# Gated cross-attention and routed FFN on eight cores: context, x and output laid out by partition, other weights asked for after the context, maxima and keys of the first head pair reordered

## The chip, the cores and the metric

The kernel runs on the 8 cores of one Trainium2 chip, one batch element per core, with no exchange between them. The time is device microseconds of the slowest core; the median of 3 runs is 250.35 us (249.57 to 250.99).

## The reference

Per batch element: 256 queries, 1601 context rows, width 128, 16 heads of 64; an FFN with one shared and seven routed experts (hidden width 352), two of which count per row. All float32.

```python
# x: (8, 256, 128)  ctx_1024: (8, 1601, 128)
q = jnp.einsum('bsd,dhf->bshf', _layernorm(x), Wq) + bq
k = jnp.einsum('bsd,dhf->bshf', ctx_1024, Wk) + bk
v = jnp.einsum('bsd,dhf->bshf', ctx_1024, Wv) + bv
probs = softmax(einsum('bqhf,bkhf->bhqk', q / sqrt(64), k))
a = einsum('bqhf,hfd->bqd', einsum('bhqk,bkhf->bqhf', probs, v), Wo) + bo
x = x + tanh(g_xattn[0]) * a
y = _layernorm(x)
probs = sigmoid(y @ Wr * routing_bias); scores, idx = top_k(probs, 2)      # normalised to sum 1
x = x + tanh(g_ffn[0]) * (expert_shared(y) + sum_e weight_e * expert_e(y)) # silu(y wg) * (y wu) @ wd
```

The sums over context rows don't depend on the order of the rows, as long as keys and values agree on it.

## The kernel before

The program is written engine by engine, with semaphores by hand; each engine runs its instructions in the order in which they stand.

Front. SyncE issues (line 293 on) x, four groups of context rows (`CTX_GROUPS`: three of 4 x 128 rows, one of 65), the bias bv twice, the first quarter of Wv (`QUAD0`, 256 columns), the rest of Wq and Wk, the gates, the rest of Wv, Wo, bo and the router's arrays. In this order: x, group 0, bv, bv, group 1, group 2, Wv quarter, group 3, Wq rest, and so on. ScalarE issues the columns of Wq and Wk for the first head pair, bq and bk (lines 434 to 437). Matmuls take float32 operands as a rounded high part and a low part, three passes for a product (`split3`, line 899). GpSimd makes the two parts of the weights (`split_weight`, lines 348 and 350) in the order Wq pair, Wk pair, Wv quarter, rest of Wq, of Wk, of Wv. For the context TensorE transposes a group (`transpose_ctx`, line 925), ScalarE copies the high part (`context_hi`), VectorE subtracts for the low part (`context_lo`). Keys are made per head pair j and chunk c of 512 context rows (`keys(j, c)`; ScalarE `keys_hi`, VectorE `keys_lo`), queries per head pair (`queries(j)`), values per quarter q of the heads and group g of 256 rows (`values(q, g)`; ScalarE `copy_values`). Biases come in through one transpose (line 1056), which waits for all four bias transfers. x is normalised on VectorE and GpSimd and transposed by TensorE (line 1052), ahead of the biases and of context group 1.

First maxima. Before the scores of a head pair the kernel needs each row's maximum: `maxima(j, u)` makes plain scores for 256 context rows (unit u of 7) into two banks, `unit_maximum` (line 623, VectorE) reduces them, `row_maximum`, a transpose and `maximum_rows` turn them into a row. For j = 0 all seven units have to be through before the loop starts; the first unit of head pair 1 follows.

Loop. For each of 8 head pairs and 7 units: scores (lines 989 and 995; 989 is the first matmul of a unit and subtracts the maximum), exponentials on ScalarE, sums of probabilities on GpSimd, weighted values (line 1013), with the maxima, keys, values and queries of later head pairs in between. Then the second layer norm, a stretch of matmuls that only keep TensorE going (`KEEP_WARM`), routing and the eight experts.

PSUM. There are five banks of kind R (maxima, scores, transposes of context, x and biases) and two of kind W (keys, queries, values, ...). The list `FIRST` (line 92) and `bank_order` give each job its bank in turn; a job waits until the job that had its bank before is read (`r_for`, `w_for`). So `FIRST` has to agree with TensorE's order.

Of the kernel before, what the change touches and what calls it, by code (L numbers as in the profile page):

```python
# [11 lines left out]
P = 128  # L12
# [61 lines left out]
def small_jobs(j, u):  # L74
# [12 lines left out]
    if (j, u) == (1, 5):  # L87
# [1 line left out]
    return jobs  # L89


FIRST = [("ctx", 0), "xnT", "bias", ("ctx", 1), ("K", 0, 0), ("q", 0), ("ctx", 2), ("V", 0, 0), ("K", 0, 1),
# [3 lines left out]

# [27 lines left out]
def build(nc, x, ctx, g_xattn, g_ffn, Wq, bq, Wk, bk, Wv, bv, Wo, bo,  # L124
# [97 lines left out]
        sem(n) for n in ("gu_mm", "silu_done", "hid_done", "h_hi", "h_lo", "down_mm", "y_done", "stored"))  # L222
    yT_done, y_ps = sem("yT_done"), sem("y_ps")

    xv = x.rearrange("(t p) d -> p t d", p=P)
    ov = out.rearrange("(t p) d -> p t d", p=P)
    flat = lambda w: w.rearrange("d h f -> d (h f)")
    PAIR0, REST = slice(0, P), slice(P, H * DH)
    QUAD0, QUAD_REST = slice(0, QH * DH), slice(QH * DH, H * DH)
# [45 lines left out]
    @block.sync  # L275
    def _(sp):
        def load_ctx(g):
            t0, m = CTX_GROUPS[g]
            if g < 3:
                sp.dma_start(ctx_raw[:, t0:t0 + m, :], ctx[t0 * P:(t0 + m) * P, :].rearrange("(t p) d -> p t d", p=P)  # L280
                             ).then_inc(ctx_loaded[g], 16)
            else:
                sp.dma_start(ctx_raw[0:KLAST, t0, :], ctx[t0 * P:SK, :]).then_inc(ctx_loaded[g], 16)

        def load_expert(e):
            k = e % RAW
            g, u, d = (shared_gate, shared_up, shared_down) if e == 0 else (routed_gate[e - 1], routed_up[e - 1], routed_down[e - 1])
            sp.dma_start(w_raw[:, k, 0:HID], g).then_inc(we_loaded[k], 16)
            sp.dma_start(w_raw[:, k, HID:2 * HID], u).then_inc(we_loaded[k], 16)
            for t, (at, n) in enumerate(HT):  # L290
                sp.dma_start(w_raw[0:n, k, 2 * HID + t * D:2 * HID + (t + 1) * D], d[at:at + n, :]).then_inc(we_loaded[k], 16)

        sp.dma_start(x1[:, :, :], xv).then_inc(x_loaded, 16)
        load_ctx(0)
        for a in range(2):
            sp.dma_start(brow[2 * NP:2 * NP + H, a * DH:(a + 1) * DH], bv).then_inc(bias_loaded, 16)
        load_ctx(1)
        load_ctx(2)
        sp.dma_start(wv_raw[:, QUAD0], flat(Wv)[:, QUAD0]).then_inc(wv0_loaded, 16)
        load_ctx(3)  # L300
        sp.dma_start(wq_raw[:, REST], flat(Wq)[:, REST]).then_inc(wq_loaded, 16)
        sp.dma_start(wk_raw[:, REST], flat(Wk)[:, REST]).then_inc(wk_loaded, 16)
        for i, g in enumerate((g_xattn, g_ffn)):
            sp.dma_start(g_raw[:, i:i + 1], g.rearrange("(a n) -> a n", a=1).to_broadcast([P, 1])).then_inc(g_loaded, 16)
        sp.dma_start(wv_raw[:, QUAD_REST], flat(Wv)[:, QUAD_REST]).then_inc(wv_loaded, 16)
        for a in range(2):
            sp.dma_start(wo2[a * DH:(a + 1) * DH, :, :], Wo.rearrange("h f d -> f h d")).then_inc(wo_loaded, 16)
        sp.dma_start(bo_row[0:1, :], bo.rearrange("(a n) -> a n", a=1)).then_inc(bo_loaded, 16)
        sp.dma_start(wr_raw[:, 0:NR], Wr).then_inc(wr_loaded, 16)
        sp.dma_start(rb[:, 0:NR], routing_bias.rearrange("(a n) -> a n", a=1).to_broadcast([P, NR])).then_inc(wr_loaded, 16)  # L310

        sp.wait_ge(wq_split, 2)
        sp.wait_ge(wk_split, 2)
        sp.wait_ge(wv_split, 2)
        sp.wait_ge(ctx_ps, len(CTX_GROUPS))
        sp.wait_ge(crow_ps, 1)
        for e in range(NE):
            if e >= RAW:
                sp.wait_ge(we_lo, e - RAW + 1)
            load_expert(e)  # L320
        for t in range(QT):
            sp.wait_ge(y_done, QT * (NE - 1) + t + 1)
            sp.dma_start(ov[:, t, :], x1[:, t, :]).then_inc(stored, 16)
        sp.wait_ge(stored, 16 * QT)
# [108 lines left out]
    def _(act):  # L433
        act.dma_start(wq_raw[:, PAIR0], flat(Wq)[:, PAIR0]).then_inc(wq0_loaded, 16)
        act.dma_start(wk_raw[:, PAIR0], flat(Wk)[:, PAIR0]).then_inc(wk0_loaded, 16)
        act.dma_start(brow[0:NP, :], bq.rearrange("(j a) f -> j (a f)", a=2)).then_inc(bias_loaded, 16)
        act.dma_start(brow[NP:2 * NP, :], bk.rearrange("(j a) f -> j (a f)", a=2)).then_inc(bias_loaded, 16)

        def xnT_hi():
# [10 lines left out]
        def context_hi(g):  # L450
            t0, m = CTX_GROUPS[g]
            n = min(m * P, SK - t0 * P)
            act.wait_ge(ctx_ps, g + 1)
            act.activation(ctxT[:, 0, t0 * P:t0 * P + n], r_bank(("ctx", g))[:, 0:n], ACT.Copy).then_inc(ctx_hi, 1)
# [5 lines left out]
        def keys_hi(j, c):  # L460
            at, n = CHUNKS[c]
            act.wait_ge(k_ps, NC * j + c + 1)
            act.activation(kT[:, j % 2, 0, at:at + n], w_bank(("K", j, c))[:, 0:n], ACT.Identity, bias=bcol[:, BK + j:BK + j + 1]).then_inc(k_hi, 1)  # L463

        def copy_values(q, g):
            t0, m = V_GROUPS[g]
            n = KLAST if t0 == KT - 1 else P
            act.wait_ge(v_ps, V_AT[(q, g)] + 1)
            act.activation(vs[0:n, q % 2, t0:t0 + m, :, :].rearrange("p t a f -> p (t a f)"), w_bank(("V", q, g))[0:n, 0:m * QH * DH],  # L469
                           ACT.Copy).then_inc(v_copied, 1)  # L470
# [33 lines left out]
        keys_hi(0, 0)  # L504
        queries_hi(0)
        context_hi(2)
        copy_values(0, 0)
        keys_hi(0, 1)
        context_hi(3)
        copy_values(0, 1)  # L510
        keys_hi(0, 2)
        copy_values(0, 2)
        keys_hi(0, 3)
        copy_values(0, 3)
# [57 lines left out]
    def _(dve):  # L572
# [28 lines left out]
        def context_lo(g):  # L601
            t0, m = CTX_GROUPS[g]
            n = min(m * P, SK - t0 * P)
            dve.wait_ge(ctx_hi, g + 1)
            dve.tensor_tensor(ctxT[:, 1, t0 * P:t0 * P + n], r_bank(("ctx", g))[:, 0:n], ctxT[:, 0, t0 * P:t0 * P + n].bitcast(F32),
                              ALU.subtract).then_inc(ctx_lo, 1)
# [6 lines left out]
        def keys_lo(j, c):  # L613
            at, n = CHUNKS[c]
            dve.wait_ge(k_hi, NC * j + c + 1)
            dve.scalar_tensor_tensor(kT[:, j % 2, 1, at:at + n], w_bank(("K", j, c))[:, 0:n], bcol[:, BK + j:BK + j + 1],  # L616
                                     kT[:, j % 2, 0, at:at + n].bitcast(F32), ALU.add, ALU.subtract).then_inc(k_lo, 1)
# [83 lines left out]
        keys_lo(0, 0)  # L701
        queries_lo(0)
        context_lo(2)
        keys_lo(0, 1)
        context_lo(3)
        unit_maximum(0, 0)
        unit_maximum(0, 1)
        keys_lo(0, 2)
# [184 lines left out]
    def _(pe):  # L893
# [164 lines left out]
        keys(0, 0)  # L1058
        queries(0)
        transpose_ctx(2)  # L1060
        values(0, 0)
        keys(0, 1)
        transpose_ctx(3)
        maxima(0, 0)
        maxima(0, 1)
        values(0, 1)
        keys(0, 2)
        maxima(0, 2)
        values(0, 2)
        maxima(0, 3)  # L1070
        keys(0, 3)
        maxima(0, 4)
        values(0, 3)
# [142 lines left out]
```

## Time and profile before

| | us |
|---|---|
| median of 3 runs | 250.35 (249.57 to 250.99) |
| profiled execution, its time | 250.47 |
| its span, slowest core (core 0) | 248.5 |
| spans of all cores | 244.2 to 248.5 |
| TensorE busy, matmuls | 237.2 (95%) |
| VectorE busy | 174.0 (70%) |
| ScalarE busy | 129.2 (52%) |
| GpSimd busy | 128.8 (52%) |
| DMA | 11368 packets, 8.39 MB; 10960 of them under 2 KB |

The span runs from the first to the last instruction of a core. Busy time of TensorE is time with a matmul in its pipeline. In the profile PE is TensorE's matmuls and PEld its weight loads, DVE is VectorE, ACT ScalarE, POOL GpSimd, SP SyncE; a q behind the name is the engine's queue of instructions, where DMAs are issued. A tile with its arrow reads output <- input. The idle time in brackets is that just before the operation, with what ended it.

### The profile page before, as it was taken

What the parts mean: (1) busy time and instruction counts of PE and PEld (TensorE: products, weight loads), DVE (VectorE), ACT (ScalarE), POOL (GpSimd) and SP (SyncE); (2) the same over time, 40 slices, a digit from 0 to 9 for tenths busy, and PEclk for the clock granted to TensorE, in tenths of its full rate; (3) what the DMA queues carried; (4) which work ended last, traced back from release to release, by engine and by line L of the source; (5) the groups of instructions that cost most, each with busy time, mean ns of one, the idle gap of its engine ahead of it and who ended that gap; (6) DMA issues with size and microseconds to landing.
All of it is one profiled execution on the core that took longest, in us unless ns stands there. A gap on an engine that the chain in (4) does not pass through costs nothing.

```text
span 248.5 us, 5518 instructions; the slowest of 8 cores (244.2 to 248.5 us)
## 1 busy us (share of the span) xinstructions
PE 237.2 (95%) x2090; PEld 182.1 (73%) x2090; DVE 174.0 (70%) x340; ACT 129.2 (52%) x258; POOL 128.8 (52%) x92
## 2 busy tenths in 40 slices
PE   5888799999999999999999999999999998999995
PEld 5566677777876787677678776876676765899994
DVE  1539764567657695979597969887884256559875
ACT  2443465554455556646574566546624633066763
POOL 4398037699874747575755675577569400100000
PEclk9999999999999999999999999999999999799999
DMA  4993000000023002110220113000000000000000
GB/s 117 218 187 57 3 1 3 0 4 3 1 65 112 3 0 87 38 51 9 81 81 10 36 55 89 0 3 0 3 0 3 1 3 0 3 0 1 3 0 21
DMA packets 11368, 8.39 MB, mean 34 GB/s; under 512 B 1534, under 2 KB 10960, under 8 KB 11344
## 3 DMA queue, kind: packets, MB, share of 16 engines
q1 hardware_dynamic: 11024, 7.92, 12.6%
q8 instruction: 17, 0.28, 0.5%
q10 hardware_dynamic: 320, 0.14, 0.2%
q14 instruction: 7, 0.06, 0.1%
HBM read 7.92 MB, written 0.13 MB: 32 GB/s over the span
## 4 chain that ended last, share of the span: by engine, by line
PE 87%; DVE 5%; DMA 3%; ACT 1%; SPq 1%; issue 1%; POOL 1%; DVEq 0%; ACTq 0%
PE PV L1013 20%; PE W L899 17%; PE R L995 15%; PE R L989 9%; PE R L1136 6%; PE R L965 4%; PE W L1033 3%; DMA wv_raw<-in_L_xattn_Wv 3%; PE W L1024 3%; DVE cmax L623 3%; PE PV L1168 2%; PE PV L1044 1%; PE W L1168 1%; PE W L1136 1%; PE W L974 1%
## 5 line engine op out<-in xcount | busy, mean ns | idle before, releaser
L483 ACT ACTIVATE probs<-R 128x512 f32<-128x512 f32 (+1 forms) x112 | 57.3, 563 | 77.7 <-PE R L995 66.3
L397 POOL TENSOR_TENSOR den<-den,probs 128x1024 f32<-128x1024 f32 x28 | 66.5, 2376 | 33.2 <-ACT probs L483 32.3
L623 DVE TENSOR_REDUCE cmax<-R 128x2 f32<-128x512 f32 (+1 forms) x112 | 65.1, 627 | 26.3 <-PE R L965 26.3
L1013 PE MATMUL PV<-probs,vs 128*64 128x256 f32 (+1 forms) x416 | 57.1, 393 | 0.1
L995 PE MATMUL R<-qT,kT 64*128 64x256 f32 (+1 forms) x624 | 45.7, 276 | 0.0
L995 PEld LDWEIGHTS R<-qT,kT 64*128 64x128 f32 (+1 forms) x624 | 43.7, 181 | 2.0
L1013 PEld LDWEIGHTS PV<-probs,vs 128*64 128x64 f32 (+1 forms) x416 | 24.9, 136 | 18.0 <-ACT probs L483 6.3
L394 POOL TENSOR_TENSOR den<-probs 128x1024 f32<-128x1024 f32 x7 | 16.6, 2373 | 23.8 <-ACT probs L483 23.8
L899 PE MATMUL W<-ctxT,wk_s 128*128 128x512 f32 (+1 forms) x96 | 28.4, 406 | 0.4 <-DVE kT L616 0.4
L616 DVE SCALAR_TENSOR_TENSOR kT<-W,bcol,kT 128x512 fp32r<-128x512 f32 (+1 forms) x32 | 20.2, 630 | 11.4 <-ACT kT L463 11.4
L899 PE MATMUL W<-wv_s,ctxT 128*128 128x256 f32 (+1 forms) x156 | 25.3, 296 | 1.8 <-POOL wv_s L350 0.9
L989 PE MATMUL R<-mrow,ones_r 64*128 64x512 f32 (+1 forms) x112 | 26.5, 470 | 0.1
L989 PEld LDWEIGHTS R<-mrow,ones_r 64*128 64x128 f32 (+1 forms) x112 | 10.1, 175 | 21.5 <-issue 13.7
L899 PEld LDWEIGHTS W<-wv_s,ctxT 128*128 128x128 f32 (+1 forms) x156 | 20.7, 190 | 3.4 <-issue 1.2
L965 PE MATMUL R<-kT,qT 64*128 64x256 f32 (+1 forms) x224 | 22.2, 277 | 0.8 <-ACT kT L463 0.6
L469 ACT ACTIVATE vs<-W 128x512 f32<-128x512 f32 (+1 forms) x28 | 15.8, 566 | 10.2 <-PE W L899 10.0
L463 ACT ACTIVATE kT<-W,bcol 128x512 fp32r<-128x512 f32 (+1 forms) x32 | 19.1, 596 | 2.8 <-PE W L899 2.6
L899 PEld LDWEIGHTS W<-ctxT,wk_s 128*128 128x128 f32 x96 | 15.7, 197 | 5.0 <-DVE kT L616 0.6
L965 PEld LDWEIGHTS R<-kT,qT 64*128 64x128 f32 x224 | 17.2, 185 | 2.3 <-issue 1.7
L405 POOL TENSOR_TENSOR den<-den 128x512 f32<-128x512 f32 x7 | 12.9, 1837 | 0.5
L671 DVE TENSOR_TENSOR w_spare<-w_raw,w_spare 128x960 fp32r<-128x960 f32 x7 | 13.1, 1876 | 0.0
L1136 PE MATMUL R<-xnT,w_spare 128*128 128x256 f32 (+1 forms) x102 | 13.1, 278 | 0.0
(136 smaller groups left out, 283.5 us busy)
## 6 DMA issues: line engine op xcount, KB each, us to landing
w_raw<-in_L_ffn_routed_gate SPq DMA_DIRECT2D x7, 176.0 KB, 2.5
w_raw<-in_L_ffn_routed_up SPq DMA_DIRECT2D x7, 176.0 KB, 2.4
wo<-in_L_xattn_Wo SPq DMA_DIRECT2D x2, 512.0 KB, 11.6
w_raw<-in_L_ffn_routed_down SPq DMA_DIRECT2D x14, 64.0 KB, 2.2
ctx_raw<-in_ctx SPq DMA_DIRECT2D x3, 256.0 KB, 5.3
wq_raw<-in_L_xattn_Wq SPq DMA_DIRECT2D x1, 448.0 KB, 8.2
wk_raw<-in_L_xattn_Wk SPq DMA_DIRECT2D x1, 448.0 KB, 9.0
wv_raw<-in_L_xattn_Wv SPq DMA_DIRECT2D x1, 384.0 KB, 9.8
```

The lines of the kernel that those rows point to most:

```text
L394: pool.tensor_tensor(den[:, j % 2], probs[:, (U - 1) % RING], probs[:, U % RING], ALU.add).then_inc(den_added, 1)
L397: pool.tensor_tensor(den[:, j % 2], den[:, j % 2], probs[:, U % RING], ALU.add).then_inc(den_added, 1)
L463: act.activation(kT[:, j % 2, 0, at:at + n], w_bank(("K", j, c))[:, 0:n], ACT.Identity, bias=bcol[:, BK + j:BK + j + 1]).then_inc(k_hi, 1)
L483: act.activation(probs[0:n, U % RING, h, 0:m * SQ], r_bank(("S", j, u, h))[0:n, 0:m * SQ], ACT.Exp).then_inc(exp_done, 1)
L616: dve.scalar_tensor_tensor(kT[:, j % 2, 1, at:at + n], w_bank(("K", j, c))[:, 0:n], bcol[:, BK + j:BK + j + 1], kT[:, j % 2, 0, at:at + n] ...
L623: dve.tensor_reduce(cmax[:, j % 2, :, h, u], r_bank(("M", j, u, h)).rearrange("p (t k) -> p t k", t=QT)[:, :, 0:w], AX.X, ALU.max).then_in ...
L899: last = pe.matmul(o, stationary(s), moving(m), start=start and i == 0, stop=stop and i == 2)
L965: last = pe.matmul(banks[h][:, t * SQ:t * SQ + n], qT[rows, j % 3, 0, t * P:(t + 1) * P], kT[rows, j % 2, 0, at:at + n], start=True, stop= ...
L989: pe.matmul(banks[h][0:w, 0:m * SQ], ones_r[rows, 0:w], mrow[rows, j % 2, 0:m * SQ], start=True, stop=False, skip_group_check=True)
L995: last = pe.matmul(banks[h][0:w, i * SQ:(i + 1) * SQ], kT[rows, j % 2, s, at:at + w], qT[rows, j % 3, r, :], start=False, stop=(s, r) == P ...
L1013: last = pe.matmul(PV[side * DH:(side + 1) * DH, h * SQ:(h + 1) * SQ], vs[0:w, q % 2, kt, a, :], probs[0:w, U % RING, h, i * SQ:(i + 1) * ...
L1136: last = pe.matmul(o[0:n, :], expert(e)[:, s, part * HID + at:part * HID + at + n], xnT[:, m, :], start=(i == 0), stop=(i == 2))
```

## The change

Context row r of the first 1536 was in partition r mod 128 and is now in partition r div 12, so that a group's four rows of a partition lie side by side in memory; the last 65 rows stay. x and the output go by pairs of rows in the same way. The bv loads move from SyncE's queue to ScalarE's. SyncE waits for context group 2 before it asks for the rest of Wq and everything behind it. On TensorE context group 3 and the first maxima come ahead of keys (0, 1), these ahead of values (0, 0), and keys (0, 2) ahead of values (0, 1); ScalarE's, VectorE's and the banks' order follow.

```diff
-FIRST = [("ctx", 0), "xnT", "bias", ("ctx", 1), ("K", 0, 0), ("q", 0), ("ctx", 2), ("V", 0, 0), ("K", 0, 1),
-         ("ctx", 3), ("M", 0, 0), ("M", 0, 1), ("V", 0, 1), ("K", 0, 2), ("M", 0, 2), ("V", 0, 2), ("M", 0, 3),
+FIRST = [("ctx", 0), "xnT", "bias", ("ctx", 1), ("K", 0, 0), ("q", 0), ("ctx", 2), ("ctx", 3), ("M", 0, 0),
+         ("K", 0, 1), ("V", 0, 0), ("M", 0, 1), ("K", 0, 2), ("V", 0, 1), ("M", 0, 2), ("M", 0, 3), ("V", 0, 2),
...
-    xv = x.rearrange("(t p) d -> p t d", p=P)
-    ov = out.rearrange("(t p) d -> p t d", p=P)
+    xv = x.rearrange("(p t) d -> p t d", t=QT)
+    ov = out.rearrange("(p t) d -> p t d", t=QT)
+    cv = ctx[0:(KT - 1) * P, :].rearrange("(p t) d -> p t d", t=KT - 1)
...
             if g < 3:
-                sp.dma_start(ctx_raw[:, t0:t0 + m, :], ctx[t0 * P:(t0 + m) * P, :].rearrange("(t p) d -> p t d", p=P)
-                             ).then_inc(ctx_loaded[g], 16)
+                sp.dma_start(ctx_raw[:, t0:t0 + m, :], cv[:, t0:t0 + m, :]).then_inc(ctx_loaded[g], 16)
...
         sp.dma_start(x1[:, :, :], xv).then_inc(x_loaded, 16)
         load_ctx(0)
-        for a in range(2):
-            sp.dma_start(brow[2 * NP:2 * NP + H, a * DH:(a + 1) * DH], bv).then_inc(bias_loaded, 16)
         load_ctx(1)
         load_ctx(2)
         sp.dma_start(wv_raw[:, QUAD0], flat(Wv)[:, QUAD0]).then_inc(wv0_loaded, 16)
         load_ctx(3)
+        sp.wait_ge(ctx_loaded[2], 16)
         sp.dma_start(wq_raw[:, REST], flat(Wq)[:, REST]).then_inc(wq_loaded, 16)
...
         act.dma_start(brow[0:NP, :], bq.rearrange("(j a) f -> j (a f)", a=2)).then_inc(bias_loaded, 16)
+        for a in range(2):
+            act.dma_start(brow[2 * NP:2 * NP + H, a * DH:(a + 1) * DH], bv).then_inc(bias_loaded, 16)
         act.dma_start(brow[NP:2 * NP, :], bk.rearrange("(j a) f -> j (a f)", a=2)).then_inc(bias_loaded, 16)
...
         context_hi(2)
+        context_hi(3)
+        keys_hi(0, 1)
         copy_values(0, 0)
-        keys_hi(0, 1)
-        context_hi(3)
+        keys_hi(0, 2)
         copy_values(0, 1)
-        keys_hi(0, 2)
         copy_values(0, 2)
...
         context_lo(2)
+        context_lo(3)
         keys_lo(0, 1)
-        context_lo(3)
         unit_maximum(0, 0)
...
         transpose_ctx(2)
-        values(0, 0)
-        keys(0, 1)
         transpose_ctx(3)
         maxima(0, 0)
+        keys(0, 1)
+        values(0, 0)
         maxima(0, 1)
+        keys(0, 2)
         values(0, 1)
-        keys(0, 2)
         maxima(0, 2)
+        maxima(0, 3)
         values(0, 2)
-        maxima(0, 3)
         keys(0, 3)
```

## Rows read from the trace of the kernel before

**Rows 1.** Span and granted clock per core.
```profile
core 0: 248.5 us, clock 0.993
core 1: 244.2 us, clock 0.998
```

**Rows 2.** Line 989, first scores: durations in ns, first and last start. Core 0, then core 1.
```profile
L989 PE MATMUL R<-mrow,ones_r x112: 327/493/501, 29.7 to 206.7; 64*128 64x512 f32 x96, 64*65 64x256 f32 x16
...
L989 PE MATMUL R<-mrow,ones_r x112: 327/493/501, 26.1 to 203.1; 64*128 64x512 f32 x96, 64*65 64x256 f32 x16
```

**Rows 3.** Busy us (instructions) of PE, PEld, DVE, ACT, POOL; PEclk, DMA, GB/s: core 0.
```profile
210.00:218.00 8.00, 7.44 (x51) 7.25 (x52) 3.35 (x14) 0.38 (x1) 0.70 (x1) 0.79 0.01 2
```

**Rows 4.** Chain that ended last, core 0, ahead of 36 us: start, length, what.
```profile
3.76 8.05 DMA wv_raw<-in_L_xattn_Wv
...
13.44 2.92 PE W L899 x9
...
16.38 0.70 ACT kT L463
...
17.10 0.75 DVE kT L616
17.85 0.13 DVE ctxT L605
17.98 2.39 DVE cmax L623 x4
```

**Rows 5.** Timeline of TensorE on core 1: start, busy us, operation, idle before.
```profile
5.88 1.01 PE L1052 MATMUL R<-ident,xn 128*128 128x128 f32 x2 [0.20 <-DVE xn L594]
6.82 0.31 PE L1056 MATMUL R<-ident,brow 32*128 32x32 f32 x1
...
7.83 1.63 PE L899 MATMUL W<-ctxT,wk_s 128*128 128x512 f32 x3
...
11.02 1.03 PE L899 MATMUL W<-wv_s,ctxT 128*128 128x256 f32 x6
11.89 0.86 PE L899 MATMUL W<-ctxT,wk_s 128*128 128x512 f32 x3
12.59 0.22 PE L925 MATMUL R<-ident,ctx_raw 65*128 65x65 f32 x1
12.74 0.74 PE L965 MATMUL R<-kT,qT 64*128 64x256 f32 x8
13.41 0.85 PE L899 MATMUL W<-wv_s,ctxT 128*128 128x256 f32 x5
```

**Rows 6.** Timeline: core 1's split of Wv, core 0's transposes of context group 2.
```profile
8.93 0.61 POOL L348 TENSOR_TENSOR wv_s<-wv_raw,ones 128x256 fp32r<-128x256 f32 x1 [1.76 <-DMA wv_raw<-in_L_xattn_Wv]
...
11.46 1.11 PE L925 MATMUL R<-ident,ctx_raw 128*128 128x128 f32 x4 [0.39 <-DMA ctx_raw<-in_ctx]
```

**Rows 7.** Timeline: DMA issues of core 0, and core 1's first context copy.
```profile
1.74 0.96 SPq L296 DMA_DIRECT2D brow<-in_L_xattn_bv  x2
...
2.42 0.28 ACTq L437 DMA_DIRECT2D brow<-in_L_xattn_bk  x1
...
5.72 0.60 ACT L454 ACTIVATE ctxT<-R 128x512 fp32r<-128x512 f32 x1 [1.40 <-PE R L925]
```

**Rows 8.** Packets in two stretches of core 0: 3.5 to 4 us, 16 to 21 us.
```profile
DMA packets 344, 0.17 MB, mean 339 GB/s; under 512 B 13, under 2 KB 344, under 8 KB 344
...
DMA packets 1608, 0.78 MB, mean 156 GB/s; under 512 B 171, under 2 KB 1592, under 8 KB 1608
```

**Rows 9.** Rest of Wq, core 0: page's DMA list, and timeline of splits and keys.
```profile
wq_raw<-in_L_xattn_Wq SPq DMA_DIRECT2D x1, 448.0 KB, 8.2
...
13.25 1.68 POOL L348 TENSOR_TENSOR wq_s<-wq_raw,ones 128x896 fp32r<-128x896 f32 x1
...
15.01 2.10 POOL L350 TENSOR_TENSOR wq_s<-wq_raw,wq_s 128x896 fp32r<-128x896 f32 x1
...
27.53 0.87 PE L899 MATMUL W<-ctxT,wk_s 128*128 128x512 f32 x3
```

## Prediction

> **What bounds the kernel now.** I read the spans of the cores first. The time is that of the slowest core, and the cores differ: core 0 needs 248.5 us, core 1 only 244.2 us [rows 1]. The next question is where they part. The instruction that opens the attention loop is the first matmul of line 989 (the first scores): it starts at 29.7 us on core 0 and at 26.1 us on core 1 [rows 2]. From there to the end core 1 takes 244.2 - 26.1 = 218.1 us and core 0 248.5 - 29.7 = 218.8 us. So 3.6 of the 4.3 us between them arise ahead of the first scores. The other 0.7 us goes with a granted TensorE clock of 0.79 between 210 and 218 us on core 0 [rows 3]. From 30 us on TensorE is busy nearly all the time, (95% of the whole span) and nothing in the change touches that part; what the change is worth is read from the first 30 us.
>
> There the chain that ended last [rows 4] is, on core 0: the transfer of the first quarter of Wv (issued 3.76, landed 11.81), its split into two parts on GpSimd (in the lines left out, until 13.44), nine matmuls on TensorE (values of group 0, then keys of chunk 1, to 16.35), ScalarE's and VectorE's parts of those keys, and from 17.98 us a train of maxima on VectorE. Read the middle: keys of chunk 1 don't use Wv at all. They only stand behind the values in TensorE's queue, and the values wait for Wv. From the end of these keys the rest is fixed: on core 0 29.70 - 16.35 = 13.35 us to the first scores, on core 1 26.1 - (11.89 + 0.86) = 13.35 us too [rows 2, 4, 5]. So the quantity to predict is T, the end of the keys of chunk 1: 16.35 on core 0, 12.75 on core 1. Core 1 differs by its transfers: Wv had landed at 8.93 there, and TensorE never waits for it [rows 6].
>
> **The change part by part.**
>
> *Values behind keys on TensorE.* Wv's landing and its split leave the way to T. Values (0,0) come behind, and the next that needs them to be out of the way is maxima (0,1). VectorE reaches those at T + 0.70 (ScalarE's part) + 0.75 + two of the four maxima of 2.39 us, or 1.2 [rows 4], so at T + 2.65. The values take some 0.9 and the maxima 0.4 of TensorE, so Wv may be split as late as T + 1.3. With T near 12.4 that is 13.7, later than the 13.44 of core 0 today. I cost it at nothing; the cover is VectorE's train, and it holds even if Wv lands no sooner.
>
> *Context group 3 and maxima (0,0) ahead of the keys.* This is new on the way to T. On core 1 the group's transposes advance TensorE by 12.74 - 12.59 = 0.15 us, eight matmuls of maxima by 13.41 - 12.74 = 0.67, so four by 0.34; the keys take 0.86 [rows 5]. If no transfer is late, T on core 1 is 11.02 (where the values started) + 0.15 + 0.34 + 0.86 = 12.37, which is 0.38 below 12.75. The bound above is that this stretch still runs at the slow matmul rate: on core 1 three 512-column matmuls take 1.63 us at 7.83 and 0.86 at 11.89, so the keys could cost 0.77 more. Maxima (0,0) are ahead of the keys on TensorE alone. VectorE still does the low part of keys (0,1) first, so its train starts no sooner in relation to T; only context_lo(3), 0.13 us [rows 4], moves in front of the wait, which makes the 13.35 us 13.2.
>
> *The new wait: all of this now stands behind group 3's landing.* Its trace bound is only from above: core 1's transposes of it ran at 12.59 without waiting for a transfer. Group 2 made core 0's TensorE wait until 11.46 [rows 6]. Group 3 is issued after Wv, and Wv lands at 11.81 on core 0. If that stays, T on core 0 is about 11.9 + 0.3 + 0.34 + 0.86 = 13.4 at the fast rate, some 14.2 at the slow one. That is the far end of the cost.
>
> *Long runs, and other weights later.* Three things pull landings forward. The two bv transfers leave SyncE's queue: 0.96 us less ahead of groups 1, 2, Wv and group 3 [rows 7]. Group 0 to 2 go in runs of 2 KB, x in 1 KB. And Wq's and Wk's other columns, 0.9 MB, are asked for only when group 2 is there. Price of a packet: in the 0.5 us from 3.5 us on, 344 packets of mostly 512 B moved at 339 GB/s, in the stretch from 16 to 21 us 1608 packets moved at 156 GB/s [rows 8]. So 512-byte packets can be served quickly and often are not. Bytes up to and with group 3: x 128 KB, three groups of 256, two pair weights of 64, Wv 128 and 32.5, or 1.2 MB. Counted from 2 us (an assumption: SyncE issues from 0.7 us on), they are through at 9.8 us with 156 GB/s and at 5.6 us with 339 GB/s: estimates from those two rows. I take 8 us, core 1's level (Wv at 8.9 less the 0.96 of issue [rows 6, 7]): there the same bytes, in short packets, made it. TensorE gets to group 3 near 11 us, so it is hidden by 3 us, and even at 9.8 it would be.
>
> The Trainium skill, "DMA: Bandwidth & Descriptors", section Specifications, puts the smallest transfer that reaches line rate at 512 B, which these packets already have; by that the longer runs alone would move nothing. The row at 339 GB/s agrees, that at 156 GB/s does not. What the sum would be if the runs bring nothing is rival A.
>
> x itself lands a little sooner too. On core 1 TensorE waits 0.20 us for xn at 5.88 [rows 5], and that is the start of the whole train. Shorter x: between 0 and 0.5 us; I take 0.2.
>
> *What is moved or put behind a wait.* SyncE waits for group 2, and behind it stand the rest of Wq, Wk and Wv, the gates, Wo, bo and the router's arrays. Who needs them first: on core 0 the rest of Wq was in 8.2 us after its issue, GpSimd splits it in 1.68 + 2.10 us, then Wk (of the same size) in the same 3.8, and keys (1,0) start at 27.53, 2.2 us ahead of the first scores [rows 9]. With first scores at 25.4 they want it at 23.2, so Wq's rest must be in by 23.2 - 7.7 = 15.5. Issued at about 8 us with the queue empty it should take under the 8.2 us of today, for which most of the time it stood behind 1.2 MB; even at 6 us it is in by 14. Cost nothing, cover 1.5 us; this is the thinnest cover of the change. Wv's rest and Wo are needed only later, in the loop. The bv transfers now stand ahead of bk in ScalarE's queue, two issues of some 0.48 us [rows 7]: bk is issued near 3.4 instead of 2.42. TensorE transposes the biases at 6.82 without waiting, so bk takes under 4.4 us from its issue; with 3.4 it lands by 7.8 at worst, where TensorE wants it at 6.6. Cost between 0 and 1.2 us, and I take 0, because the pair weights ahead of it on that queue are through by then. ScalarE itself is kept a us longer from its first work, but it idles 1.40 us ahead of group 0 on core 1 [rows 7]. Output: the two stores keep their size and row length, 512 B, 0.
>
> *Sum.* First scores on every core: 26.1 - 0.38 - 0.15 - 0.2 = 25.4. The last of eight cores is not the mean one: I add 0.3 for it. 25.7 + 218.1 + 0.7 (one of eight will again meet a clock dip near 210 us) = 244.5 us of span. The profiled run took 250.47 us at a span of 248.5, so 1.97 around it: 246.5 us. The profiled run is near the median of 250.35, so no correction. That is 3.85 us or 1.5% faster.
>
> **The rivals.**
> A: the transfers stay as slow as on core 0 today, but Wv's split is off the way. T = 13.4 to 14.2, first scores 26.6 to 27.4, so 26.6 + 218.1 + 0.7 + 1.97 = 247.4 to 248.2 us. For it: core 0 issues the same transfers at the same times as core 1 and gets them 3 us later, so the queue is not all of it. Against: core 1 shows that nothing in the queue itself needs more than 8 us. If the rule on 512 B holds for these landings, this is the case that it leads to.
> B: bk is late, TensorE stands at the bias transpose, in front of group 1 and all keys: up to 1.2 more, 247.5 us with 1.0.
> C: the transfers land so early that the matmuls run on without a gap and reach the fast rate by the first keys (1.63 becomes 0.86): T some 0.8 to 1.2 lower, 245.3 to 245.7 us.
> D: as A, but group 3 lands a us behind Wv (12.8) and the matmuls are at the slow rate: T = 12.8 + 0.3 + 0.5 + 1.6 = 15.2, first scores 28.4, 249.2 us, within 0.5% of before.
> E, on the other side: the gate becomes the path. If group 2 lands at 11.4 as on core 0 and the rest of Wq then takes its 8.2 us again, it lands at 20.0, GpSimd is done with Wk's rest at 27.7 and the first scores start at 29.9: 29.9 + 218.8 + 1.97 = 250.7 us, and each us more on that transfer adds one: 252 with 9.5 instead of 8.2. It decides from the point where Wq's rest lands after 15.5 us; the result is slower than before from 19.8 on, by over 0.5% from 20.9 on.
>
> **How the numbers follow.** Forecast 246.5 (244.9 to 247.2): 0.55. A 0.16, B 0.07, C 0.08, D 0.08 (one in four of these still counts as faster), E 0.06, half of it slower by over 0.5%. Range 244.9 to 249.0: it takes in A, B, C and the low edge of D. 0.5% of 250.35 is 1.25 us, about what a measurement of this kernel tells from no change, so faster means below 249.1: 0.55 + 0.16 + 0.07 + 0.08 + 0.02 = 0.88; same 0.09; slower 0.03.
>
> **What would show it.** Right: first matmul of line 989 between 25 and 26 us on all cores and their spans within 1.5 us of each other; no Wv transfer in the chain ahead of 16 us; keys (0,1) ending near 12.3; Wv's split done before T + 1.3; GpSimd's split of Wq's rest starting by 14; 384 packets of 2 KB for the context; the loop still 218.1 us. Wrong: an idle time of TensorE ahead of the transposes of line 925 ended by group 3's transfer (A, D), ahead of line 1056 (B), or TensorE's keys (1,0) waiting for the split on GpSimd (E).

## The result, and the profile after

The changed kernel takes 249.19 us (median of 10 runs, 247.91 to 249.46) beside 250.32 us for the kernel before (median of 10): ratio 0.9955, 95% interval 0.9934 to 0.9975. It is faster by 0.45%, where 1.5% was forecast, and 249.19 us lies above the range. Some executions run with the cores of one die at a lower granted clock and take 270 us or more (one of those ten of the kernel before took 274.62); all ratios and comparisons leave them out. The profiled execution took 249.46 us at a span of 247.7.

Spans and clocks of cores 0, 1 and 5, and the start of the first scores on them (line 989 of before is line 990 here), answering to [rows 1, 2]:

```profile
core 0: 246.4 us, clock 0.986
core 1: 247.0 us, clock 0.990
...
core 5: 247.7 us, clock 0.978
```

```profile
L990 PE MATMUL R<-mrow,ones_r x112: 327/493/501, 27.4 to 204.5; 64*128 64x512 f32 x96, 64*65 64x256 f32 x16
...
L990 PE MATMUL R<-mrow,ones_r x112: 327/493/502, 27.5 to 204.6; 64*128 64x512 f32 x96, 64*65 64x256 f32 x16
...
L990 PE MATMUL R<-mrow,ones_r x112: 327/493/501, 28.5 to 205.6; 64*128 64x512 f32 x96, 64*65 64x256 f32 x16
```

Core 0 gained 2.3 us ahead of the first scores (29.7 to 27.4), core 1 lost 1.4 (26.1 to 27.5). All eight lie between 26.5 and 28.5 us, where before they lay between 26.1 and 29.7. The slowest is now core 5. Its TensorE, to be read beside [rows 5] (start, busy us, operation, idle before and what ended it):

```profile
5.53 0.66 PE L926 MATMUL R<-ident,ctx_raw 128*128 128x128 f32 x4 [1.00 <-DMA ctx_raw<-in_ctx]
6.02 0.68 PE L1053 MATMUL R<-ident,xn 128*128 128x128 f32 x2
8.74 0.31 PE L1057 MATMUL R<-ident,brow 32*128 32x32 f32 x1 [2.04 <-DMA brow<-in_L_xattn_bk]
8.98 1.11 PE L926 MATMUL R<-ident,ctx_raw 128*128 128x128 f32 x4
9.74 1.63 PE L900 MATMUL W<-ctxT,wk_s 128*128 128x512 f32 x3
...
11.81 1.16 PE L926 MATMUL R<-ident,ctx_raw 128*128 128x128 f32 x5
12.90 0.79 PE L966 MATMUL R<-kT,qT 64*128 64x256 f32 x4
13.63 1.60 PE L900 MATMUL W<-ctxT,wk_s 128*128 128x512 f32 x3
15.07 0.86 PE L900 MATMUL W<-wv_s,ctxT 128*128 128x256 f32 x6
```

Read the third line: TensorE stands 2.04 us at the transpose of the biases until bk is in, and everything else, context group 1 first, is queued behind it. On the eight cores this wait is 2.2, 1.8, 1.4, 1.2, 1.0, 2.0, 1.8 and 2.0 us; before, no core had it. The chain that ended last, core 5, says the same:

```profile
3.17 5.53 DMA brow<-in_L_xattn_bk
8.69 0.04 issue
8.74 0.31 PE R L1057
```

bk was issued at 3.17 and took 5.53 us. (The four bias loads count on one semaphore and the trace names the one issued last, so "bk" stands for the last of them to be in; the bv loads right ahead of it are late with it, as the packets below show.) What the change was to bring did come. The split of Wv starts at 8.45 on core 5 (between 7.8 and 8.5 on all cores; 8.9 to 11.9 before, where [rows 6] has core 1's), TensorE never waits for it, and the transposes of groups 2 and 3 run as five in one go (11.81), with no wait for group 3. And the thin cover held: the rest of Wq, asked for at 8.07 us behind the gate, is in before 12.71:

```profile
8.07 0.35 SPq L300 DMA_DIRECT2D wq_raw<-in_L_xattn_Wq  x1
8.45 0.61 POOL L347 TENSOR_TENSOR wv_s<-wv_raw,ones 128x256 fp32r<-128x256 f32 x1 [1.33 <-DMA wv_raw<-in_L_xattn_Wv]
...
12.71 1.68 POOL L347 TENSOR_TENSOR wq_s<-wq_raw,ones 128x896 fp32r<-128x896 f32 x1 [2.84 <-DMA wq_raw<-in_L_xattn_Wq]
```

### The profile page after: what moved, and what is told of

The parts are those of the page before. It is cut to its first block, busy times and chain, and to the rows that moved or that the text cites. A ratio compares the mean times of both kernels' runs of the same rounds, so it can differ in the third digit from the quotient of the medians.

```text
span 247.7 us, 5518 instructions; the slowest of 8 cores (245.2 to 247.7 us)
## 1 busy us (share of the span) xinstructions
PE 235.7 (95%) x2090; PEld 181.7 (73%) x2090; DVE 173.9 (70%) x340; ACT 129.2 (52%) x258; POOL 128.7 (52%) x92
## 3 DMA queue, kind: packets, MB, share of 16 engines
q1 hardware_dynamic: 9680, 7.91, 13.3%
## 4 chain that ended last, share of the span: by engine, by line
PE 89%; DVE 5%; DMA 2%; ACT 1%; ACTq 1%; issue 1%; DVEq 0%
PE PV L1014 21%; PE W L900 18%; PE R L996 15%; PE R L990 9%; PE R L1137 6%; PE R L966 5%; PE W L1034 4%; PE W L1025 3%; DVE cmax L624 3%; DMA brow<-in_L_xattn_bk 2%; PE PV L1169 2%; PE PV L1045 1%; PE W L1169 1%; PE W L1137 1%; PE W L975 1%
## 5 line engine op out<-in xcount | busy, mean ns | idle before, releaser
L624 DVE TENSOR_REDUCE cmax<-R 128x2 f32<-128x512 f32 (+1 forms) x112 | 65.2, 627 | 26.3 <-PE R L966 26.3
L990 PE MATMUL R<-mrow,ones_r 64*128 64x512 f32 (+1 forms) x112 | 26.6, 470 | 0.1
L990 PEld LDWEIGHTS R<-mrow,ones_r 64*128 64x128 f32 (+1 forms) x112 | 10.1, 175 | 21.4 <-issue 13.7
L900 PE MATMUL W<-wv_s,ctxT 128*128 128x256 f32 (+1 forms) x156 | 24.4, 290 | 1.1 <-DVE kT L617 0.7
```

What stands on the lines that cost most here:

```text
L624: dve.tensor_reduce(cmax[:, j % 2, :, h, u], r_bank(("M", j, u, h)).rearrange("p (t k) -> p t k", t=QT)[:, :, 0:w], AX.X, ALU.max).then_in ...
L900: last = pe.matmul(o, stationary(s), moving(m), start=start and i == 0, stop=stop and i == 2)
L990: pe.matmul(banks[h][0:w, 0:m * SQ], ones_r[rows, 0:w], mrow[rows, j % 2, 0:m * SQ], start=True, stop=False, skip_group_check=True)
```

## The experiments

All are eight-core kernels with the times of the kernel before taken beside them on the same chip; ratios are to it. "First scores" is the range over the cores. Two bases occur: the changed kernel, and u1_bv_sp.

**bv back on SyncE.**

```diff
         load_ctx(0)
+        for a in range(2):
+            sp.dma_start(brow[2 * NP:2 * NP + H, a * DH:(a + 1) * DH], bv).then_inc(bias_loaded, 16)
         load_ctx(1)
...
-        for a in range(2):
-            act.dma_start(brow[2 * NP:2 * NP + H, a * DH:(a + 1) * DH], bv).then_inc(bias_loaded, 16)
```

> The changed kernel with one part undone: the two bv loads stand on SyncE again, between context groups 0 and 1. Theory 1 (the bias transpose waits for bk, because bk is issued 0.8 us later behind bv on ScalarE's queue and then meets the whole context backlog): bk is issued near 2.4 again, TensorE's wait ahead of the bias transpose (line 1057 in the changed kernel), 1.0 to 2.2 us on the eight cores, falls under 0.4 us, keys (0,1) end near 12.5 to 13.0 and the first scores start at 25.8 to 26.3 on most cores; time 247.2 to 248.0 us. Theory 2 (bk is late because the contexts' 2 KB packets hold up every small transfer beside them, wherever bv stands): the wait stays over 1 us and the time stays within 0.3 us of the changed kernel's 249.2. Theory 3 (the front is shorter, but the clock dips between 205 and 220 us give it back): first scores earlier by 1.5 us, time not under 248.7.

Ratio 0.9901 (0.9863 to 0.9939); the six executions that count took 246.69 to 248.5 us, 247.65 in the median. The wait ahead of the bias transpose is gone on all cores, first scores start at 24.1 to 26.9 us. So this one part of the change costs, in the changed kernel, about 0.5% by the estimates (0.9955 against 0.9901); the two intervals still touch, and what makes the case is the wait in the traces together with u6 and e1 below, whose intervals lie apart from the changed kernel's. Theory 1 held: the wait is gone and 247.65 lies in its range of 247.2 to 248.0, though T, the end of keys (0,1), ranges from 10.9 to 13.7 us over the cores and not from 12.5 to 13.0. Core 5 after the edit, for the lines above:

```profile
6.32 0.31 PE L1057 MATMUL R<-ident,brow 32*128 32x32 f32 x1
6.81 1.12 PE L926 MATMUL R<-ident,ctx_raw 128*128 128x128 f32 x4 [0.18 <-DMA ctx_raw<-in_ctx]
7.58 1.63 PE L900 MATMUL W<-ctxT,wk_s 128*128 128x512 f32 x3
```

Keys (0,0) start at 7.58 instead of 9.74; the prediction had 7.83 - 0.2.

**The layout undone in the changed kernel** (`xv`, `ov` and `load_ctx` as before).

> The changed kernel with the layout undone: context, x and output go by rows of 512 B again; bv on ScalarE's queue, the wait for context group 2 and the new order stay. Theory 1: bk is issued as late as in the changed kernel, so the wait ahead of the bias transpose stays at 1 us or more; context group 2 lands later than the 7.7 us of the changed kernel, near 9. Time 249 to 250. Theory 2 (the 2 KB packets hold bk up): the wait ahead of the bias transpose is gone or under 0.4 us, and the time is below the changed kernel's if the contexts don't become the next wait.

Ratio 0.9992 (0.9973 to 1.0012). TensorE still waits 0.6 to 2.4 us at the bias transpose, on all cores: the 2 KB packets aren't what holds bk up. Without the long runs the change brings nothing that can be measured.

**The bias transpose behind the queries.**

```diff
-        bank = r_for("bias")
-        pe.wait_ge(bias_loaded, 16 * 4)
-        pe.transpose(bank[:, 0:2 * H], brow[:, :], ident[0:2 * H, 0:2 * H]).then_inc(bias_ps, 1)
         transpose_ctx(1)
         keys(0, 0)
         queries(0)
+        bank = r_for("bias")
+        pe.wait_ge(bias_loaded, 16 * 4)
+        pe.transpose(bank[:, 0:2 * H], brow[:, :], ident[0:2 * H, 0:2 * H]).then_inc(bias_ps, 1)
```

> The changed kernel with the bias transpose moved on TensorE (and in the banks' order, and on ScalarE and VectorE) from ahead of context group 1 to behind queries (0); all loads as changed. If the bias wait is what holds the train, TensorE goes on with context group 1 at 6.3 to 6.6 us, or waits for that group's landing (1.7 + about 5 us = 6.7), keys (0,0) start near 7.6 instead of 9.0 to 9.7, keys (0,1) end at 12.2 to 12.8, first scores start at 25.4 to 26.0 on all cores; time 246.8 to 247.8 us. If the cause lies elsewhere (matmuls at the slow rate, dips near 210 us), the time stays at 249 within 0.4 us.

Ratio 0.9922 (0.9888 to 0.9956), 247.8 us; the loads are asked for as late as in the changed kernel, and by the estimates most of the loss is back all the same (the intervals overlap). Seven cores start the first scores at 24.8 to 26.9. Core 5 does at 29.5: there group 0 was in only at 6.6 us. A smaller wait takes the place of the old one, 0.5 to 1.0 us ahead of the first maxima on ScalarE's queries, which stand behind the bias columns. Core 4:

```profile
11.73 0.50 PE L966 MATMUL R<-kT,qT 64*128 64x256 f32 x4 [0.99 <-ACT qT L459]
```

**Only the bv loads moved, in the kernel before.**

> The kernel before with one part of the change alone: the two bv loads moved to ScalarE's queue ahead of bk. Theory 1: bk is issued near 3.1 us instead of 2.4, TensorE waits at the bias transpose for 0.5 to 2 us on the cores that were early. The slowest core is set by Wv's landing, which the 1 us less on SyncE's queue brings forward, so the time moves by under 1 us either way, 249.5 to 251. Theory 2 (only the 2 KB packets make bk late): no wait at the bias transpose over 0.4 us, time 249.5 or less.

Ratio 1.0084 (1.0051 to 1.0117): this part alone makes the kernel slower, by more than I had expected. TensorE waits 2.7 to 4.4 us at the bias transpose and the first scores start at 29.1 to 31.7. Without the gate the rest of Wq and Wk is also in flight before the biases are in; that this makes the wait longer than in the changed kernel is my reading, no run separates it. Core 0:

```profile
11.85 0.31 PE L1056 MATMUL R<-ident,brow 32*128 32x32 f32 x1 [4.32 <-DMA brow<-in_L_xattn_bk]
```

**One more part undone on the base of u1_bv_sp**: no gate; short runs; the order of before.

> Base is u1_bv_sp (the changed kernel with bv on SyncE's queue again; ratio 0.9901 to before, first scores at 24.1 to 26.9 us). One more part undone: SyncE no longer waits for context group 2 ahead of the rest of Wq. If the other weights take the early transfers' share of the engines (theory: the gate is worth something), groups 1 and 2 land later and the first scores start 0.3 to 1 us later, ratio 0.993 to 0.996. If the queue is served in its order and the gate is idle (rival), the first scores stay at 24 to 27 us and the ratio at 0.990.

> Base is u1_bv_sp. One more part undone: context, x and output in rows of 512 B as before, the gate and the new order kept. Theory (512-byte packets are slow here, as the stretch at 156 GB/s showed): groups 0 to 2 land later, TensorE waits for groups 1 and 2 on more cores, first scores 0.7 to 1.5 us later, ratio 0.993 to 0.997. Rival (512 B is long enough for full rate): no change, 0.990.

> Base is u1_bv_sp. One more part undone: the order of before (values (0,0) ahead of keys (0,1), context group 3 and the first maxima behind them); runs and gate kept. Theory A (the prediction's): with Wv landing near 8.5 us the values have no wait left, and the order is worth only the 0.4 us that lie between the values and the group 3 transposes plus maxima; first scores 0.3 to 0.5 us later than in u1, ratio 0.991 to 0.993. Theory B (the order is the main part of the gain): Wv still lands late on the slow cores, TensorE waits for its split there, first scores up to 2 us later on them, ratio 0.996 to 0.999.

| | ratio | 95% interval | first scores, us |
|---|---|---|---|
| u1_bv_sp, all three | 0.9901 | 0.9863 to 0.9939 | 24.1 to 26.9 |
| u4_no_gate | 0.9912 | 0.9893 to 0.9930 | 24.7 to 27.5 |
| u5_short_runs | 0.9895 | 0.9874 to 0.9916 | 26.3 to 27.5 |
| u6_old_order | 0.9875 | 0.9855 to 0.9895 | 25.2 to 27.4 |

None of the three can be told from u1 by its time: each part is covered by the other two. u6 is the fastest kernel of the study, by its estimate 0.8% below the changed one (0.9875 against 0.9955, intervals apart), and it lacks the new order altogether. Theory A held for it as far as the mechanism goes: its Wv is in early (the split starts at 8.3 to 9.3 us) and TensorE has no wait for the split. The 0.1 to 0.3% that the order was to bring isn't seen in the time. The time is set by the slowest core, and there the four kernels are close (26.9 to 27.5). On the mean of the eight cores the first scores start at 25.6 in u1, 25.9 in u4, 26.8 in u5 and 26.6 in u6: each part may be worth something on a typical core and not on the last one, but this is one execution of each, and the cores differ by up to 2.8 us in it.

**Each part alone, in the kernel before.**

> The kernel before with one part alone: SyncE waits for context group 2 before it asks for the rest of Wq. Theory (the early transfers share the engines with 0.9 MB of weights that nobody needs yet): Wv's quarter lands at 9 to 10 us on every core instead of 8.8 to 11.8, context groups a little sooner, TensorE no longer waits for Wv's split; first scores at 26.1 to 27.8, ratio 0.991 to 0.994. Rival (served in order of issue, the gate is idle): Wv lands at 11.8 on the slow cores as before, ratio 0.999 to 1.001.

> The kernel before with one part alone: the new order of context group 3, the first maxima, keys (0,1) and values (0,0). The prediction's step: Wv's landing and split leave the way, T is then set by context group 3, which stands behind Wv in the queue. If group 3 lands right behind Wv (11.8 on the slow cores), T there is 13.2 to 14 instead of 16.3, first scores 26.5 to 27.5, ratio 0.990 to 0.994. If group 3 lands a us or more later than Wv, TensorE idles ahead of its transposes and the gain is under 1 us: 0.996 to 1.000.

> The kernel before with one part alone: context, x and output laid out by partition, so that a group goes in 128 packets of 2 KB instead of 512 of 512 B. bk is issued as before (2.4), group 1 behind bv (2.7). Theory: no wait at the bias transpose (2 KB packets are not what delays bk); groups 1 and 2 and Wv's quarter land 1 to 2.5 us sooner on the slow cores, Wv by 9.5; ratio 0.990 to 0.994, as the gate alone gave (0.9912), since both take away the same wait. Rival (512 B is enough for full rate): Wv lands near 11 on the slow cores still, ratio over 0.997.

Gate alone 0.9912 (0.9885 to 0.9938), order alone 0.9949 (0.9929 to 0.9968), long runs alone 0.9934 (0.9910 to 0.9959). All three are clear of noise, and they don't add: 0.9, 0.5 and 0.7% would be 2.0%, and all three together (u1) bring 1.0%. In good part they remove the same wait. Before, TensorE waits for Wv's split on five cores (0.3 to 2.2 us); with the gate alone on one (1.15 us, on the core that is first anyway), with the long runs alone on two (0.6 and 1.7), with the order alone on none. The gate is one line:

```diff
         load_ctx(3)
+        sp.wait_ge(ctx_loaded[2], 16)
         sp.dma_start(wq_raw[:, REST], flat(Wq)[:, REST]).then_inc(wq_loaded, 16)
```

With the gate alone GpSimd's split of Wv's quarter starts at 8.5 to 9.6 us, 9.1 on the mean of the cores; before, at 8.9 to 11.9, mean 10.6. The earliest and the latest, cores 0 and 3:

```profile
8.45 0.61 POOL L349 TENSOR_TENSOR wv_s<-wv_raw,ones 128x256 fp32r<-128x256 f32 x1 [1.46 <-DMA wv_raw<-in_L_xattn_Wv]
...
9.63 0.61 POOL L349 TENSOR_TENSOR wv_s<-wv_raw,ones 128x256 fp32r<-128x256 f32 x1 [2.57 <-DMA wv_raw<-in_L_xattn_Wv]
```

The rival, that the queue is served in its order and the gate idle, fell: 0.9 MB that are asked for behind Wv delay Wv. With the runs alone the same split starts at 8.6 to 11.1. With the order alone Wv's split starts at 10.2 to 12.2, and TensorE idles ahead of line 925 instead, for the context: on core 2 1.75 us for group 1, on core 4 1.52 us ahead of groups 2 and 3. A wait for group 3 by itself, the one that the prediction weighed, stands on cores 5 and 7 only (0.60 and 0.42 us). Cores 2 and 5:

```profile
9.78 1.12 PE L925 MATMUL R<-ident,ctx_raw 128*128 128x128 f32 x4 [1.75 <-DMA ctx_raw<-in_ctx]
...
11.61 0.28 PE L925 MATMUL R<-ident,ctx_raw 65*128 65x65 f32 x1 [0.60 <-DMA ctx_raw<-in_ctx]
```

The first scores start at 26.3 to 28.7, on the slowest cores (2 and 4) a us later than I had expected.

**Why bk takes 5.5 us.** First, bv out of the way of both queues: a tile of its own, asked for behind the gate, transposed at the end of the first maxima.

> The changed kernel with bv taken out of the first bias transpose: bv has a tile of its own, is asked for on SyncE behind the gate (after the rest of Wk) and is transposed behind the maxima's transpose of the first head pair. ScalarE issues bk right after bq, and SyncE's queue has no bv ahead of context group 1. If late bk and the place in the queue are all that the change lost, bk is issued near 2.3, TensorE doesn't wait at the bias transpose and waits less for group 1 than u1 does (up to 0.9 us there): keys (0,0) start at 7.2 to 7.8 on all cores, first scores 24.5 to 25.7, time 246.3 to 247.3 us, ratio 0.984 to 0.988. If the clock dips near 210 us or the spread between the cores take the rest, the ratio stays at u1's 0.990.

Ratio 0.9938 (0.9917 to 0.9958): a miss. bk is issued at 2.35, as in the kernel before, and TensorE waits for it again, 0.2 to 1.6 us on seven cores. What differs from u1 is only that context group 1 goes out at 1.6 instead of 2.6. (The edit also has a price of its own: from T to the first scores it takes 14.1 to 14.3 us instead of 13.2 to 13.3, as bv's transpose and copy stand on that way.) So bk can be late without bv's two loads ahead of it; what was issued ahead of it on the other queue is the suspect. Then ScalarE's queue turned round, biases first:

> The changed kernel with ScalarE's queue turned round: bq, bv, bv and bk are issued first (0.7 to 2.6 us), the first pair's columns of Wq and Wk behind them; everything else as changed. Theory (bk lands late only because it is issued behind the big context transfers of SyncE's queue, whose group 1 is issued near 1.7 us and group 2 near 2.1): now bk is issued near 2.4, still behind groups 1 and 2, so its landing comes forward by about 0.7 us and the wait at the bias transpose shrinks to 0.3 to 1.3 us; but the pair columns of Wq and Wk, issued near 2.9 and 3.3, land near 8 and hold up GpSimd's splits, so keys (0,0) start no sooner than 9; time 248.8 to 250. Rival (the time in flight of bk is a matter of the ring's own contents, the pair columns ahead of it): bk lands before 5.5 us, no wait at the bias transpose.

Ratio 0.9977 (0.9955 to 0.9999). bk, issued at 2.16, is waited for on two cores only (0.6 and 0.9 us; b1, with the pair weights ahead of bk: on seven), so the loads ahead of it on ScalarE's own queue have a share too, and neither theory is right by itself. Now it is the weights of the first pair, issued behind it at 2.5 and 2.9, that come late. TensorE waits 1.3 to 2.9 us for the split of Wk on seven cores. Core 4:

```profile
9.95 1.65 PE L900 MATMUL W<-ctxT,wk_s 128*128 128x512 f32 x3 [2.85 <-POOL wk_s L349]
```

A large load in that place is as late as a small one: on core 4 the pair columns of Wq and Wk, issued at 2.54 and 2.94, are in 5.5 us later, bk of the changed kernel 5.5 us after 3.17. The last two runs hold one queue fixed and move the other.

```diff
+        sp.wait_ge(bias_asked, 1)     # e1_hold_group1
         load_ctx(1)
...
         act.dma_start(brow[NP:2 * NP, :], bk.rearrange("(j a) f -> j (a f)", a=2)).then_inc(bias_loaded, 16)
+        act.sem_inc(bias_asked, 1)
```

> The changed kernel, all queues as changed, but SyncE holds context group 1 and everything behind it until ScalarE has issued bk (near 3.5 us instead of 1.7). Theory A (a late small load is served behind what was issued ahead of it on either queue): bk, issued at 3.1, now has only x and group 0 ahead and lands before 6.5; no wait at the bias transpose, or under 0.3 us; in its place TensorE waits for group 1, which lands near 7.5 to 8.5; first scores 26 to 27.5, time 248 to 249. Theory B (what delays bk is ScalarE's own queue, the pair weights and the bv loads ahead of it): bk lands near 8 to 8.7 as in the changed kernel and the wait stays.

> The changed kernel with bv back on SyncE, but behind context group 1 instead of ahead of it (u1_bv_sp has it ahead and no wait). ScalarE's queue is that of before: bk issued near 2.4, group 1 near 1.7. Theory A: bk and the bv loads are now behind group 1 and land later than in u1; TensorE waits 0.2 to 1.5 us at the bias transpose, as in b1_bv_later; group 1 is there by then. Ratio between u1's 0.990 and the changed kernel's 0.9955. Theory B: bk lands as in u1, no wait, and since group 1 comes a us sooner the time is below u1's, ratio 0.986 to 0.989.

e1, with ScalarE's queue word for word that of the changed kernel: ratio 0.9892 (0.9862 to 0.9923). bk is issued at 3.17 as in the changed kernel. Five cores don't wait for it at all; on cores 1, 5 and 7 the weight load of the transpose waits 0.3 to 0.7 us. Core 5, queue and TensorE:

```profile
3.17 0.47 ACTq L440 DMA_DIRECT2D brow<-in_L_xattn_bk  x1
...
6.99 0.18 PEld L1060 LDWEIGHTS R<-ident,brow 32*128 32x128 f32 x1 [0.33 <-DMA brow<-in_L_xattn_bk]
6.99 0.31 PE L1060 MATMUL R<-ident,brow 32*128 32x32 f32 x1
```

Context groups 1 and 2 go out 2 us later, and the kernel is faster than the changed one (intervals apart). e3, with ScalarE's queue that of before and group 1 ahead of bv and bk: 0.9903 (0.9874 to 0.9933), and a wait of 0.3 to 1.4 us at the biases on all cores. Theory A held in both for the waits. In e1 TensorE waits for group 1 in their place, 0.4 to 0.8 us on six cores, and the first scores start at 24.2 to 27.5. Side by side, with times in us:

| | bk issued | group 1 issued | TensorE's wait at the bias transpose |
|---|---|---|---|
| changed | 3.1 to 3.2 | 1.6 | 1.0 to 2.2, all cores |
| e3 | 2.3 | 1.6 | 0.3 to 1.4, all cores |
| e1 | 3.1 to 3.2 | 3.6 | 0 on five cores, 0.3 to 0.7 on three |
| u1 | 2.3 | 2.6 | none |

So both queues count. One thing stays open: e3 keeps a wait of up to 1.4 us and can't be told from u1 by its time (0.9903 and 0.9901), u1 waiting up to 0.9 us for group 1 at the next place.

Packets of ScalarE's queue (q10) show when the loads are really served, core 5 of the changed kernel, from 5 to 6 and from 7 to 8 us:

```profile
q10 hardware_dynamic: 9, 0.00, 0.6%
...
q10 hardware_dynamic: 49, 0.01, 4.6%
```

49 packets of that queue run between 7 and 8 us, four us after its last issue. A bias load is 32 of them (the queue has 384 packets in this kernel and 320 in u1, which has two bias loads fewer on it), so bk isn't alone, a part of bv is as late; in u1_bv_sp none of that queue runs on this core between 6 and 9 us.

**The clock near 210 us.**

> u6_old_order (context in long runs, the wait for group 2, bv on SyncE, the order of before; ratio 0.9875) with one addition far behind the change: 14 transposes that only keep TensorE going fill its gap of about 1 us between the last weighted values and the last sum of probabilities, near 205 us. In the changed kernel 6 of 8 cores need 218.8 us or more from the first scores to the end, with the clock at its low level for a while between 205 and 220 us, in the kernel before 2 of 8; the others need 218.1. If the gap is what lets the clock fall, all cores come to 218.1 to 218.3 and the time falls by 0.7 us: ratio 0.984 to 0.986. If the fall comes from the wait for the second layer norm further on, nothing changes: 0.9875.

Ratio 0.9903 (0.9876 to 0.9930), not better than u6's 0.9875. The gap is filled: TensorE is busy for all of 205 to 210 us, where it was for 3.97 us on seven of u6's cores. Three cores need 219.9 to 220.1 us from the first scores to the end, five 218.5 to 218.6. The granted clock still falls behind 205 us on those three, where it did on seven of u6's cores, and the added transposes cost the others 0.4 us. So fewer cores show the fall in this one execution, but it isn't gone, nothing is gained in time, and what makes it fall stays open.

## Why the prediction was wrong

**The step that failed** is the price of the bias loads. The prediction took from "transposes the biases at 6.82 without waiting" [rows 5, 7] that bk is in flight for under 4.4 us (core 1's transpose less core 0's issue), and carried this over to an issue 0.8 us later: "lands by 7.8 at worst", cost taken 0. But time in flight isn't a property of the load. It depends on what both queues have issued ahead of it, and the change moved both at once: bk later, and context groups 1 and 2 a us earlier. With bk late and group 1 held back the wait is 0 to 0.7 us (e1), with both early 0.3 to 1.4 (e3), with bk late and group 1 early, as in the change, 1.0 to 2.2, and with bk early and group 1 behind bv none (u1). bk took 5.53 us on core 5 and was in between 7.8 and 8.7 us, past the bound on seven of eight cores. Rival B named the wait and the place; its price of 1.2 us at most and its chance of 0.07 were both too small.

**The sum, redone for core 5.** The bias transpose starts at 8.74 where 6.82 - 0.2 was forecast: 2.12 us. The first maxima advance TensorE by 13.63 - 12.90 = 0.73 instead of 0.34, and the keys (0,1) take 1.60 instead of 0.86: 1.1 us, 0.74 of it because the keys run at the slow rate of [rows 5]. The granted clock of that core is 0.50 (1.2 GHz) from 10 to 15 us; the other seven cores take 0.96 to 1.45 us for these keys. The group 3 transposes give 0.2 back. T is 15.23 where the forecast has 12.37 - 0.2, the first scores start at 28.5 instead of 25.7. The rest of the span is 219.2 instead of 218.8, and what lies around it 1.76 instead of 1.97. That makes 246.5 + 2.8 + 0.4 - 0.2 = 249.5; measured in this execution 249.46.

**Without that step** the forecast would still have been low, though inside its range. u1_bv_sp has the wait removed and measures 0.9901, or 247.9 us on the 250.35 of before. Its slowest core starts the first scores at 26.9 instead of 25.7, because group 0 is in at 5.3 only and TensorE waits for groups 0 and 1 for 1.3 us in all; I had taken core 1's landings for every core and 0.3 us for the last of eight. And 5 of its 8 cores have the low clock for a while between 205 and 220 us, as 6 of 8 in the changed kernel's profiled execution do and 2 of 8 in that of before. It is worth 0.7 to 1.6 us on a core. Core 5 of the changed kernel, answering to [rows 3]:

```profile
210.00:218.00 8.00, 7.43 (x51) 7.05 (x51) 3.49 (x16) 1.03 (x3) 0.70 (x1) 0.81 0.01 2
```

I had counted it once, for one core in eight. The profiled execution of before wasn't typical in this. A mean granted clock below 0.995 stands on 3 of its 8 cores, but on 6.5 of 8 in the mean of 62 other executions of the same kernel, and on 5.9 of 8 in the mean of the changed kernel's ten. The mean clock doesn't tell where in the span the clock was low, but nothing in it says that the change made low stretches more frequent: it was the count taken from one trace that was too small.

**What held.** The chain ahead of 30 us was the place: after it, cores without a clock dip need 218.1 to 218.3 us, before 218.1 to 218.2. From T to the first scores 13.2 us were forecast, and 13.2 to 13.3 measured on all cores. Values (0,0) behind the keys cost nothing and Wv's split is off the way. Group 3's landing is hidden. GpSimd's split of Wq's rest starts at 12.7, forecast by 14, needed by 15.5: rival E didn't come. Rivals A and D (slow landings) fell; Wv's split starts by 8.54 on every core. Rival C (fast matmuls from the first keys on) didn't come in the changed kernel, where the first keys take 1.63 us on all cores; in u1 it did on cores 1 and 7 (0.95 and 0.94 us), and these two have the first scores first, at 24.1 and 24.4.

**What was mis-sized** besides: the worth of the order, 0.4 us on core 1. It shows in the time while Wv is late (a4_order 0.9949); with the runs and the gate in place it can't be measured (u6). And the gate, which I costed as a risk and a small help, is by its estimate the largest single part, though its interval overlaps those of the other two.

By the Trainium skill, "DMA: Bandwidth & Descriptors", section "Issuing engines are not separate DMA queues", transfers from ScalarE and SyncE run on the same 16 engines and interleave, and a second issuing engine saves only the issue time. The runs agree, and add the price: bv's loads took 0.9 us off SyncE's issue and put 1.0 to 2.2 us on TensorE. The prediction drew from the Trainium skill, the same page, section Specifications, that packets of 512 B already reach line rate and that longer runs alone would move nothing. The runs of this case differ from that: the long runs alone give 0.9934 (0.9910 to 0.9959), and in the changed kernel they make 0.9955 out of 0.9992 (u2). With gate and order in place and bv on SyncE they give nothing that can be measured in the time (u5).

## What to carry to other kernels

A small load that somebody waits for belongs ahead of those big ones that can wait, in time of issue over all queues together (d1 shows the other side: what is pushed back must have slack); moving it to an idle queue but later in time can cost more than the queue slot saves. When a change reorders loads, price each landing from what both queues have in flight at its issue, not from its time in flight before. Where several edits aim at one wait, try them one by one: here a single wait on a semaphore, which holds back loads that nobody needs yet, brought as much as all three, as far as the intervals tell (0.9912 and 0.9901).

## What the runs showed of the hardware

Asking for context groups 1 and 2, 0.5 MB, 2 us later (e1: the three issues end at 4.51 instead of 2.54) gave a kernel 0.6% below the changed one by its estimate (0.9892 against 0.9955), and asking for 0.9 MB of weights 3 to 4 us later (a3) brought the split of Wv's quarter forward by 1.5 us on the mean of the cores and by 2.2 on the slowest (11.87 to 9.63), although those weights were issued behind Wv on the same queue. I had expected a load to be slowed only by what stands ahead of it. Cores that issue the same transfers at the same times don't get them at the same time: the start of Wv's split is spread over 2.9 us before and 0.8 us in the changed kernel, the first scores over 3.6 and 2.0. Which core is last changes from kernel to kernel, and none of the edits removed the spread.
